# First stage of a Perceiver layer: context turns in two banks, seven unused products ahead of them, biases loaded later

**Trace summary.** One profiled execution on the slowest core, in us unless ns is written; L12 is line 12 of the kernel. 1 busy time (PEld: TensorE's weight loads), 2 busy tenths in 40 slices (PEclk: granted clock), 3 DMA queues, 4 the chain that ended last, 5 costly groups with the idle time before them and its releaser, 6 DMA issues. The chain is left out here.

```text
span 1836.5 us, 27615 instructions
## 1 busy us (share of the span) xinstructions
PE 1666.9 (91%) x7746; PEld 1269.7 (69%) x7746; DVE 1373.5 (75%) x2450; ACT 1091.6 (59%) x1995; POOL 597.0 (33%) x775
## 2 busy tenths in 40 slices
PE   6899999999999997779789879878885999999998
PEld 4488888888888885546457447534454788888886
DVE  4255546555554655189999999999986999999996
ACT  2644444444444443467667666665543888888886
POOL 0100000000000001348779778767743122222231
PEclk9899999999999998879989989989997999999999
DMA  6011111121114001432202202200038266454110
GB/s 212 24 47 47 47 46 46 49 89 46 46 46 144 0 1 29 148 116 60 103 17 65 104 12 59 92 1 1 1 93 294 83 233 217 156 167 165 24 29 1
DMA packets 90466, 144.95 MB, mean 79 GB/s; under 512 B 9616, under 2 KB 42528, under 8 KB 90384
## 3 DMA queue, kind: packets, MB, share of 16 engines
q1 hardware_dynamic: 84736, 132.47, 21.4%
q0 software_dynamic: 5648, 11.55, 2.8%
HBM read 216.83 MB, written 29.66 MB: 134 GB/s over the span
## 5 line engine op out<-in xcount | busy, mean ns | idle before, releaser
L935 POOL TENSOR_TENSOR state_C<-state,BC_rows 128x256 f32<-128x256 f32 x512 | 388.9, 760 | 146.9 <-DVE state L1257 133.2
L1023 PE MATMUL bankY<-state_C,ident 128*128 128x256 f32 x1024 | 340.6, 424 | 76.7 <-POOL state_C L935 74.7
L1257 DVE TENSOR_TENSOR_SCAN state<-dA,bank_dx 128x256 f32<-128x256 f32 x512 | 346.5, 677 | 16.2 <-issue 7.8
L1023 PEld LDWEIGHTS bankY<-state_C,ident 128*128 128x128 f32 x1024 | 177.5, 197 | 213.6 <-POOL state_C L935 192.7
L1130 ACT ACTIVATE dA<-delta,channel_params 128x252 f32<-128x252 f32 x512 | 247.4, 499 | 95.7 <-DVE state L1257 94.0
L668 DVE TENSOR_REDUCE neg_max<-bankS 128x1 f32<-128x512 f32 x128 | 88.3, 691 | 213.5 <-PE bankS L531 208.1
L1222 DVE TENSOR_TENSOR bank_dx<-bank_dx,BC_rows 128x256 f32<-128x256 f32 x512 | 211.4, 413 | 1.1
L865 POOL DMA_DIRECT2D channel_params<-in_L_attn_A_log x1 | 0.9, 930 | 627.0 <-POOLq L496 627.0
L267 PE MATMUL bankJ<-Wv_HL,ctxT_HL 128*128 128x512 f32 x768 | 195.1, 404 | 1.5 <-DVE ctxT_HL L280 1.5
L267 PE MATMUL bankJ<-ctxT_HL,Wk_HL 128*128 128x512 f32 x768 | 192.2, 399 | 0.0
L267 PEld LDWEIGHTS bankJ<-Wv_HL,ctxT_HL 128*128 128x128 f32 x768 | 144.4, 193 | 32.4 <-issue 1.9
(11 more groups left out here) (254 smaller groups left out, 2829.2 us busy)
## 6 DMA issues: line engine op xcount, KB each, us to landing
Ve<-in_L_ffn_V SPq DMA_DIRECT2D x24, 2048.0 KB
We<-in_L_ffn_W SPq DMA_DIRECT2D x24, 2048.0 KB
Woe<-in_L_ffn_W_out SPq DMA_DIRECT2D x24, 2048.0 KB
slot_rows_scratch<-zeros SPq DMA_DIRECT2D x65, 258.0 KB, 7.3
ctx_rows<-in_ctx SPq DMA_DIRECT2D x16, 1024.0 KB, 6.7
Win<-in_L_attn_W_in SPq DMA_DIRECT2D x64, 256.0 KB, 3.1
BC_rows<-bc_scratch SPq DMA_DIRECT2D x16, 1024.0 KB, 10.5
xnT_then_slot_buffers<-slot_rows_scratch SPq DMA_DIRECT2D x23, 258.0 KB, 2.6
```

The source lines that it names most:

```text
L935: pl.tensor_tensor(hc[:, n % 4, :], hs[:, n % 4, :], BC[:, q % 2, 1, n, :], ALU.mult).then_inc(hc_ok, 1)
L1023: pe.matmul(bankY[j % 2][:, 0:QT], ident[:, :], hc[:, n % 4, :], start=False, stop=(n == N - 1)).then_inc(y_mm, 1)
L1257: dve.tensor_tensor_scan(hs[:, n % 4, :], dA[:, i % NA, :], bx[i % NX], 0.0, ALU.mult, ALU.add).then_inc(sc, 1)
```

**Old kernel.**

| what | value |
|---|---|
| time before, median of 3 runs | 1834.29 us (1831.9 to 1838.06) |
| profiled execution: time, span | 1838.3 us, 1836.5 us |
| first matmul of the kernel | 11.51 us from the span's start |
| first V product | 21.69 us |
| first K product | 35.47 us |
| Q product | 50.76 to about 80 us |
| first matmul of the second stage | 87.26 us |

**Computes.**

```python
x = x + xattn(layernorm(x), ctx, ctx, Wq, bq, Wk, bk, Wv, bv, Wo, bo)  # x (16,64,512), ctx (16,512,512)
x = x + mamba(layernorm(x), ...)
x = x + experts(layernorm(x), ...)
def xattn(query, key, value, ...):                                     # 16 heads of 32
    Q = split_heads(query @ Wq + bq)
    K = split_heads(key @ Wk + bk)
    V = split_heads(value @ Wv + bv)
    attn = softmax(Q @ K.T / sqrt(32))
    return merge_heads(attn @ V) @ Wo + bo
```

**Change tried.** On GpSimd the zeroing of `zeros` and the iota now come ahead of the bias loads, and the bias loads wait for context block 0. TensorE waits for the zeroing and runs seven float32 products of the identity with 512 columns of zeros into a bank that nobody reads, then turns block 0 alternately into `bankT` and `bankS[0]`, so that a group waits only for the low copy of the group two before it. ScalarE takes the square root ahead of the fourth V copy, and scales bq behind it.

```diff
--- before.py
+++ after.py
@@ -238,13 +238,23 @@
             k_hi, k_lo = sem("K_H_ready"), sem("K_ready")
             LO, HI = slice(0, 64), slice(64, P)
 
+            bankT2 = bankS[0][:, :].rearrange("p (a b) -> p a b", b=P)
+
+            def turn_bank(g, j):
+                return bankT2 if isinstance(g, int) and g == 0 and j % 2 else bankT
+
             def turn(pe, g, b, j):
 
                 if j == 0:
                     pe.wait_ge(ctx_in[b], 16 * (g // 2 + 1) if isinstance(g, int) else g * 8 + (16 - 8 * b))
-                pe.wait_ge(t_cp, KD * g + j + 1)
+                if isinstance(g, int) and g == 0:
+                    if j > 1:
+                        pe.wait_ge(t_cp, j)
+                else:
+                    pe.wait_ge(t_cp, KD * g + j + 1)
+                bank = turn_bank(g, j)
                 for k in range(KC):
-                    mm = pe.transpose(bankT[:, k, :], ctxs[:, b, k, j * P:(j + 1) * P], ident[:, :])
+                    mm = pe.transpose(bank[:, k, :], ctxs[:, b, k, j * P:(j + 1) * P], ident[:, :])
                 mm.then_inc(t_mm, 1)
 
             def project(pe, g, b, u):
@@ -272,12 +282,12 @@
                 if j == 0 and not (isinstance(g, int) and g < 2):
                     act.wait_ge(j_mm, NP * (g - 1))
                 act.wait_ge(t_mm, KD * g + j + 1)
-                act.activation(ctxT[:, b, 0, j, :], bankT[:, :, :].rearrange("p a b -> p (a b)"),
+                act.activation(ctxT[:, b, 0, j, :], turn_bank(g, j)[:, :, :].rearrange("p a b -> p (a b)"),
                                ACT.Copy).then_inc(c_hi, 1)
 
             def ctx_low(dve, g, b, j):
                 dve.wait_ge(c_hi, KD * g + j + 1)
-                dve.tensor_tensor(ctxT[:, b, 1, j, :], bankT[:, :, :].rearrange("p a b -> p (a b)"),
+                dve.tensor_tensor(ctxT[:, b, 1, j, :], turn_bank(g, j)[:, :, :].rearrange("p a b -> p (a b)"),
                                   ctxT[:, b, 0, j, :], ALU.subtract).then_inc(t_cp, 1)
 
             def copy_v(act, g, b, u):
@@ -340,15 +350,16 @@
                         pl.wait_ge(ident0, 1)
                         pl.affine_select(out=ident[:, :], in_=ident[:, :], compare_op=ALU.not_equal, fill=1.0,
                                          base=0, pattern=[[-1, P]], channel_multiplier=1).then_inc(ident_ok, 1)
+                        pl.memset(zeros[:, :], 0.0).then_inc(z_ok, 1)
+                        pl.wait_ge(z_ok, 1)
+
+                        pl.iota(zeros[:, D:D + 1], pattern=[[0, 1]], base=TOK, channel_multiplier=1,
+                                allow_small_or_imprecise_dtypes=True).then_inc(z_ok, 1)
+                        pl.wait_ge(ctx_in[0], 16)
                         for n in ("bk", "bq", "bv"):
                             with nc.allow_non_contiguous_dma("bias by channel"):
                                 pl.dma_start(bias[n][:, :], a["L0_xattn_" + n].rearrange("(k p) -> p k", p=P)).then_inc(b_in, 16)
                         pl.dma_start(bo[:, :], a["L0_xattn_bo"].partition_broadcast(P)).then_inc(b_in, 16)
-                        pl.memset(zeros[:, :], 0.0).then_inc(z_ok, 1)
-                        pl.wait_ge(z_ok, 1)
-
-                        pl.iota(zeros[:, D:D + 1], pattern=[[0, 1]], base=TOK, channel_multiplier=1,
-                                allow_small_or_imprecise_dtypes=True).then_inc(z_ok, 1)
 
                     @block.tensor
                     def _(pe):
@@ -362,6 +373,8 @@
                             mm.then_inc(turned, 1)
 
                         pe.wait_ge(ident_ok, 1)
+                        pe.wait_ge(z_ok, 1)
+                        spin(pe, bankJ[0], zeros[:, 0:D], 7)
                         for j in range(KD):
                             turn(pe, 0, 0, j)
                         pe.wait_ge(w_ok, 2)
@@ -397,12 +410,13 @@
 
                         for j in range(KD):
                             ctx_high(act, 0, 0, j)
-                        act.wait_ge(b_in, 64)
-                        act.activation(bqs[:, :], bias["bq"][:, :], ACT.Copy, scale=SCALE).then_inc(bqs_ok, 1)
-                        for u in range(KD):
+                        for u in range(KD - 1):
                             copy_v(act, 0, 0, u)
                         act.wait_ge(var_ready, 1)
                         act.activation(std[:, :], veps[:, :], ACT.Sqrt).then_inc(std_ready, 1)
+                        copy_v(act, 0, 0, KD - 1)
+                        act.wait_ge(b_in, 64)
+                        act.activation(bqs[:, :], bias["bq"][:, :], ACT.Copy, scale=SCALE).then_inc(bqs_ok, 1)
                         for u in range(KD, NP):
                             k_high(act, 0, u)
                             copy_x(2 * (u - KD))
```

**Forecast.** It took a serial ramp on one core as the bound: TensorE idle until block 0 lands at 11.51 us, then turns and first V unit at about half speed. Minus 5.6 and minus 2.7 make 8.3 us: 1826 us, range 1821 to 1832.

**Effect.** New time over old: 0.9953, so close to no change.

The changed kernel took 1826.93 us, median of 6 runs (1825.04 to 1829.35), against 1836.62 us for the kernel before (6 runs, 1831.9 to 1838.21). The ratio is 0.9953, 95% interval 0.9938 to 0.9968: faster by about 0.5%. The profiled executions have spans of 1827.6 and 1836.5 us, 8.9 us apart.

The account below looks back on a forecast made before the run.

Parts of the forecast that it names:

- Its sum was 8.3 us: Whole kernel: minus 5.6 us from the turns and minus 2.7 from the V product, giving 1826 us.
- The turns, forecast minus 5.6: Four turns of context block 0: at full speed in two banks about 4.6 us in all against 10.2.
- its 4.6 us: Time of block 0's turns in all, reckoned as 0.60 + 2 x (0.60 + 1.41) us.
- two round trips less one turn: Block 0's turns: how far behind the first turn the last one was said to begin.
- The V product, forecast minus 2.7 by the products: V product behind the turns: at full speed from its start, 11.2 us against 13.9.
- The products' end, forecast 11.2 us: Seven products before block 0 lands: three at half speed, four at full, 8.8 us, ending near 11.2; no delay.
- The landing of block 0, for which no gain was counted: Start of the kernel: block lands at 11.51 us, just as the products end; no gain from an earlier landing.
- its way to the slower side: All seven products at half speed (12.3 us) and biases holding the first K copies: 1841 us; slower had chance 0.04.
- The deviation, for which nothing was counted: Deviation ahead of the last V copy: counted as nothing, since DVE by then needs only to keep its own pace.
- All of it reaching the end: Everything behind the V product is a TensorE chain, so the 8.3 us should reach the kernel's end.

**Why the prediction came true in its time and not in all of its steps.**

**Main cause.** It is the second PSUM bank for the four turns (groups of transposes) of context block 0. Put alone into the kernel before, it brought the first K product 7.32 us forward, of the 10.09 us that the whole change brings, and the time down to 0.9973 of before (interval 0.9957 to 0.9988). Taken out of the changed kernel, it put that product 7.81 us back, 1.24 of them since the seven products ended later in that execution, and left 0.9986 (0.9974 to 0.9997). Between two kernels with late biases and without products it is worth 5.62 us there (33.45 and 27.83). The later bias loads come second, with 2.0 us. With two banks the seven products add 0.9 to 2.5 us at the first K product, and with one bank, where they ended 1.36 us too late for the first turn, 0.26. In the whole time that is too little to be told: without them the kernel took 0.9958 of before (0.9942 to 0.9973), with them 0.9953 (0.9938 to 0.9968).

**The time.** The prediction was 1826 us in a range of 1821 to 1832; it became 1826.93. Its sum was 8.3 us. The traces give 8.86 us at the first product with V in the second stage: 1.88 by an earlier first turn, 5.40 by the turns, 2.81 by the V product, 0.34 between the first K and the first Q product, less 1.57 given back in the second stage. The prediction had neither the gains of 1.88 and 0.34 nor the loss of 1.57, and it is luck that they nearly cancel. The medians are 9.7 us apart in the six runs of each kernel, and 7.8 against the later 28 runs of the kernel before, so the runs do not tell the sum to within a microsecond.

**The turns, forecast minus 5.6.** Right in size: from the first turn to the V product 10.18 us became 4.78, minus 5.40. Two turns follow without a wait, then 0.98 us of waiting, two more, and 1.50 us of waiting for the last copies. The prediction's words for it were wrong, and its 4.6 us right: the last turn begins one round trip and one turn behind the first (2.62 us), not two round trips less one turn, and the second round trip leads from there to the V product.

**The V product, forecast minus 2.7 by the products.** The size was right, 13.78 to 10.97 us, but the step behind it held only in part. The prediction had the seven products pay TensorE's slow start in place of the V product. With two banks and no products the V product took 11.00 us in the kernel before and 12.35 in the changed one; with products and one bank it took 13.08. So the products are neither enough nor in each execution needed, and what TensorE does between them and the V product counts. In one bank a turn of 0.6 us is followed by 1.41 us of idleness; there the granted clock fell after two quick turns and averaged 0.56 over the first V unit, half speed for most of it. With two banks and products the four turns kept their 0.60 to 0.66 us; with two banks alone in the kernel before the fourth turn reached 0.70 us, and in the changed kernel without products full speed came within the first V unit, which was copied 4.37 us after its start instead of 3.00.

The Trainium skill, "TensorE: Matmul & The Clock Gate", section "What's actually happening", says that half rate is the default state, which activity releases, and that the check of activity runs on freely without starting anew with the kernel. These traces agree: behind 9.51 us without a product a turn took 1.09 us, behind the seven products 0.60; and seven products with the same start took 7.66, 8.90, 8.35 and 7.69 us in four kernels that begin alike.

**The products' end, forecast 11.2 us.** They ended at about 9.6 us: the slow part was mis-sized. Three of seven products were counted at half speed, some 5.3 us by the forecast's 0.88 us for one at full speed, while in the changed kernel about 3.2 us of the products were slow. In the execution with the turns put back into one bank it was about 5.2 us, and the first turn was delayed to 10.87. That the products were done just as the block landed is thus in part luck.

**The landing of block 0, for which no gain was counted.** This step failed. Making the bias loads wait for the block, in the kernel before and with nothing else changed, moved the first turn from 11.51 to 9.51 us. While the biases were in flight the DMA engines were as busy, and moved 232 GB/s instead of 408. Their packets took about 1.6 us of all 16 engines ahead of the block's landing (an estimate: 13.9% of the first 11.5 us). The prediction saw the bias loads as a danger for the first K copies, as its way to the slower side, up to 1841 us, a figure that it did not work out; they held nothing, since bq was scaled at 26.07 us, right behind the fourth V copy.

The Trainium skill, "DMA: Bandwidth & Descriptors", section "Rules for kernel authors", says that a load whose last dimension is not contiguous becomes one descriptor for each element, as three of these loads of 2 KB are. The number of descriptors is shown by no run here. The trace has 48 packets of 128 bytes for the three loads; they took 0.72 us of the 16 engines among the first large loads and 0.13 when issued later. The 256 KB of bo took 0.82 us, so by the time of their packets the strided loads are a part of the delay and not the whole.

**The deviation, for which nothing was counted.** Small, but not nothing: with the square root put back behind the fourth V copy the first Q product came 0.37 us later, as the first turned x waited 0.31 us.

**All of it reaching the end.** This failed for 1.57 us. At the start of the second stage the softmax waits for GpSimd's additions to x, which a quicker TensorE does not shorten: in all eight traces the product that waits for the softmax starts 9.16 to 9.18 us behind the stage's first. The V unit after that wait ran at half speed for a part: 4.59 us instead of 2.99. Among the eight traces the four with an idle time of 2.40 to 2.99 us there have a V unit of 3.0 us behind it, and the four with 3.21 to 3.45 us one of 4.6. That is a pattern over kernels and not an experiment, so the cause of this loss is argued and not shown; the additions themselves were not moved.

**What stays open.** With early biases in the otherwise changed kernel the first turn came at 10.74, not at 11.5 us; the biases were issued 0.36 us later than in the kernel before, and the remaining 0.4 us are not explained. How much of the products' 0.9 to 2.5 us, and of the second bank's 5.6 to 7.8, is the moment at which the clock happened to rise can't be told from one trace of each kernel.

**What to carry to other kernels.**

Where one bank is filled, copied out by two engines and filled again, a second bank can be worth more than the waits that it removes if it keeps TensorE from idling between short bursts. What products that only bring TensorE to full speed have gained can be lost again if such a sparse stretch follows them, and they delay the work if they end late. Small loads whose data is needed late belong behind the first large load that the kernel waits for, and an earlier start should be followed to the next wait that does not move with it.

**What the runs showed of the hardware that was not expected.**

- Products of zeros, with a result that nobody reads, brought TensorE to full speed: the turns behind them took 0.60 us instead of 1.09.
- Full speed was lost within two rounds of a 0.6 us turn and a 1.41 us wait; the turns then took 1.12 us.
- Four small loads, 0.26 MB in all, delayed a 1 MB load that was issued ahead of them by 2.0 us. The three of 2 KB took almost as much of the DMA engines' time as the one of 256 KB (0.72 and 0.82 us).
- In the opening of the kernel before (11.51 to 21.69 us) the granted clock reads 1.00 while turns take 1.09 to 1.11 us; there only the durations tell the speed.
